# Layer 0: score tiles and exponentials handed over by halves of 512 columns

## What was changed

In layer 0 the semaphore that tells that scores are ready (`t_ps`) and the one that tells that an exponential is done (`exp_ok`) now count halves of 512 columns and not tiles of 1024. TensorE signals after each half of a score tile, ScalarE runs one exponential for each half and signals after each, and TensorE waits for the matching half before it overwrites that half of `ps_t` and before it weighs with that half of `prob`. The other users of the two semaphores wait for the same points as before, counted in halves.

```diff
--- before.py
+++ after.py
@@ -390,7 +390,7 @@
 
                 def begin_pair(kind, mb, s):
                     if not (kind == "first" and s == 0):
-                        wait(sp, t_ps, mb * 2 * S + 2 * S + 2 * s)
+                        wait(sp, t_ps, (mb * 2 * S + 2 * S + 2 * s) * NH)
                         load_second_keys(s // NT, 1)
                     first_operands(kind, mb, s)
 
@@ -659,7 +659,7 @@
                         free(kind, mb, unit)
                         (mean if unit[0] == "lm" else variance)(mb, unit[1], ps_f[BANK[kind, unit]][:])
 
-                def scores(mb, s, j):
+                def scores(kind, mb, s, j):
                     u, t = s // NT, s % NT
                     v = u % 2
                     it, ss = mb * PAIRS + PAIRS + u, mb * S + S + s
@@ -670,13 +670,15 @@
                         pe.wait_ge(mx_in, it * 32 + 32)
                     if j == 0 and t == 4:
                         pe.wait_ge(kb_in[1], it * 32 + 32)
-                    wait(pe, exp_ok, mb * 2 * S + 2 * S + 2 * s + j)
                     own = slice(t * P, (t + 1) * P)
                     for g in range(NH):
+
+                        if not (kind == "first" and s == 0 and j == 0):
+                            pe.wait_ge(exp_ok, (mb * 2 * S + 2 * S + 2 * s + j - 1) * NH + g + 1)
                         pe.matmul(halves(ps_t, g), ka[v][:, j, own], halves(qa[v][:, j], g), start=True, stop=False)
                         mm = pe.matmul(halves(ps_t, g), kb[0:D + 6, j, own], halves(qb[v][0:D + 6, j], g),
                                        start=False, stop=True)
-                    mm.then_inc(t_ps, 1)
+                        mm.then_inc(t_ps, 1)
 
                 def search(it, u, i):
 
@@ -705,8 +707,8 @@
                         wait(pe, stage_ok, mb * PAIRS + PAIRS + u)
                     if u == 0:
                         pe.wait_ge(v_ok, mb * NT + NT + t + 1)
-                    pe.wait_ge(exp_ok, mb * 2 * S + 2 * S + 2 * s + 2)
                     for g in range(NH):
+                        pe.wait_ge(exp_ok, (mb * 2 * S + 2 * S + 2 * s + 1) * NH + g + 1)
                         for j in range(2):
                             mm = pe.matmul(halves(ps_o[D * j:D * j + D], g), vt[:, t, u * P + D * j:u * P + D * j + D],
                                            halves(prob[SLOT[2 * s + j]], g), start=t == 0, stop=t == NT - 1)
@@ -737,7 +739,7 @@
                                 weigh(mb - 1, S - 1)
 
                     three = None not in tiles
-                    scores(mb, s, 0)
+                    scores(kind, mb, s, 0)
                     extra(kind, mb, s)
                     if t == NT - 1 and ahead(kind, u):
                         turn_maxima(it + 1)
@@ -753,12 +755,12 @@
                         if kind != "last" and s == EXCITE_AT:
                             excite(mb + 2)
                         weigh_before()
-                        scores(mb, s, 1)
+                        scores(kind, mb, s, 1)
                         search_at(1)
                         filler(kind, mb, s, 1)
                         search_at(2)
                     else:
-                        scores(mb, s, 1)
+                        scores(kind, mb, s, 1)
                         search_at(1)
                         weigh_before()
                         search_at(2)
@@ -808,7 +810,7 @@
                 for k in (0, 1):
                     tail_project(k, range(CC - 1))
                 sums(last - 1)
-                pe.wait_ge(exp_ok, last * TILES)
+                pe.wait_ge(exp_ok, last * TILES * NH)
                 for k in (2, 3):
                     tail_project(k, range(CC - 1))
                 pe.wait_ge(zc_ok, last)
@@ -881,10 +883,11 @@
                 def exps(mb, s, j):
                     i = 2 * s + j
                     before = SLOT_BEFORE[i]
-                    act.wait_ge(t_ps, mb * 2 * S + 2 * S + i + 1)
                     wait(act, o_ps, mb * S + S + before // 2 + 1)
                     wait(act, zacc_ok, mb * 2 * S + 2 * S + before + 1)
-                    act.activation(prob[SLOT[i]][:], ps_t[:], ACT.Exp).then_inc(exp_ok, 1)
+                    for g in range(NH):
+                        act.wait_ge(t_ps, (mb * 2 * S + 2 * S + i) * NH + g + 1)
+                        act.activation(halves(prob[SLOT[i]], g), halves(ps_t, g), ACT.Exp).then_inc(exp_ok, 1)
 
                 def maxima_rows(it):
                     act.wait_ge(tr_ps, it + 1)
@@ -1370,7 +1373,7 @@
                         wait(pool, z_ps, mb * PAIRS + PAIRS + s // NT)
                     else:
                         pool.wait_ge(zacc_ok, i - 1)
-                    pool.wait_ge(exp_ok, i + 1)
+                    pool.wait_ge(exp_ok, (i + 1) * NH)
                     if t == 0:
                         pool.tensor_tensor(zacc[j][:], prob[SLOT[2 * s + j]][:], ones[:, 0:1].broadcast_to([P, N]),
                                            ALU.mult).then_inc(zacc_ok, 1)
```

## The program it belongs to

```python
# x: (8, 512, 32, 32); N = 1024 tokens, heads = 8, d = 64
xf = (x * cw[:, :, None, None]).reshape(B, C, N).transpose(0, 2, 1)   # cw: squeeze-excite gate
Q = heads_split(xf @ Wq.T + bq)
K = heads_split(xf @ Wk.T + bk)
V = heads_split(xf @ Wv.T + bv)
scores = jnp.einsum('bhnd,bhmd->bhnm', Q, K) / d ** 0.5
bias = (1.0 - mf[:, :, :, None] * mf[:, :, None, :]) * NEG            # mf: spatial mask
w = jax.nn.softmax(scores + bias, axis=-1)
attn = jnp.einsum('bhnm,bhmd->bhnd', w, V)
y = _layernorm(xf + attn @ Wo.T + bo, gamma, beta)
# layer 1: a second attention, a two-layer MLP with Mish, and a residual
```

## Baseline

| what | value |
|---|---|
| time, median of three runs | 3863.88 us (3862.81 to 3867.01) |
| the profiled execution: own time, and its span | 3864.68 us, 3862.9 us |
| busy share of the span: PE, DVE, ACT, POOL | 95%, 55%, 50%, 49% |
| layer 0's score matmuls, first to last | 123.8 to 2232.4 us |
| ACT exponentials of layer 0: count, each | 512, 1.03 us |
| PE idle ahead of the scores, ended by an exponential, 150 to 1870 us | 3.5 us |
| the same, 2125 to 2180 us | 5.9 us |
| the same, 2180 to 2240 us | 10.2 us |
| DVE busy and POOL busy, 2125 to 2180 us | 20.60 us, 46.44 us |

### One profiled run, no edit

The page is one execution under the profiler, slowest core; times in us unless marked ns, Lnnn a source line. Parts: engine busy times, 40 slices in busy tenths (PEclk is TensorE's granted clock), DMA queues, the critical chain, the costliest instruction groups (busy, mean ns, idle before and its releaser), DMA issues. The chain is left out here.

```text
span 3862.9 us, 49410 instructions
## 1 busy us (share of the span) xinstructions
PE 3663.4 (95%) x14840; PEld 2134.0 (55%) x14840; DVE 2133.4 (55%) x2742; ACT 1949.2 (50%) x2831; POOL 1895.8 (49%) x1023
## 2 busy tenths in 40 slices
PE   4889999999999999999999768999999999999997
PEld 3546555556566565565565324455555555555554
DVE  4454463543644644635533225686868686868676
ACT  1233445454454454454544533575757575757565
POOL 0366687687687786886877830031313030303030
PEclk7999999999999999999999889999999999999999
DMA  6354535444454556354454123345444454636352
GB/s 213 89 152 143 172 102 161 154 128 154 135 178 124 141 155 182 98 166 154 126 154 110 46 95 87 82 127 159 137 148 148 137 174 119 196 102 200 98 159 90
DMA packets 250134, 530.42 MB, mean 137 GB/s; under 512 B 45264, under 2 KB 51024, under 8 KB 247792
## 3 DMA queue, kind: packets, MB, share of 16 engines
q1 hardware_dynamic: 249840, 526.82, 46.2%
HBM read 326.65 MB, written 115.34 MB: 114 GB/s over the span
## 5 line engine op out<-in xcount | busy, mean ns | idle before, releaser
L1378 POOL TENSOR_TENSOR zacc<-zacc,prob 128x1024 f32<-128x1024 f32 x448 | 1071.2, 2396 | 275.0 <-ACT prob L887 274.4
L887 ACT ACTIVATE prob<-ps_t 128x1024 f32<-128x1024 f32 x512 | 524.9, 1025 | 1011.9 <-PE ps_o L711 502.9
L1201 DVE TENSOR_REDUCE nmax<-ps_s 128x1 f32<-128x1024 f32 x512 | 626.4, 1224 | 737.4 <-PE ps_s L695 736.6
L1953 ACT ACTIVATE prob<-ps_s,nmax 128x1024 f32<-128x1024 f32 x512 | 569.6, 1113 | 505.7 <-DVE nmax L2082 502.9
L2082 DVE TENSOR_REDUCE nmax<-ps_s 128x1 f32<-128x1024 f32 x512 | 602.5, 1218 | 230.0 <-PE ps_s L1773 214.8
L1785 PE MATMUL ps_o<-prob,vs 128*64 128x512 f32 x2048 | 499.6, 609 | 5.2 <-DVE vs L2093 4.5
L711 PE MATMUL ps_o<-prob,vt 128*64 128x512 f32 x2048 | 501.4, 611 | 1.1 <-ACT prob L887 1.1
L676 PE MATMUL ps_t<-qa,ka 128*128 128x512 f32 x1024 | 459.3, 449 | 29.9 <-ACT prob L887 19.6
L677 PE MATMUL ps_t<-qb,kb 70*128 70x512 f32 x1024 | 409.3, 400 | 0.0
L695 PE MATMUL ps_s<-ka,qa 128*128 128x512 f32 x1024 | 351.7, 425 | 33.4 <-DMA ka<-mask_rows 21.0
L2261 POOL TENSOR_TENSOR al<-stage,ah 128x1024 fp32r<-128x1024 f32 x32 | 76.1, 2378 | 602.7 <-ACT ah L2001 602.7
(11 more groups left out here) (236 smaller groups left out, 5311.0 us busy)
## 6 DMA issues: line engine op xcount, KB each, us to landing
wm<-split_weights SPq DMA_DIRECT2D x114, 512.0 KB, 4.4
split_queries_keys<-sh SPq DMA_DIRECT2D x128, 256.0 KB, 2.0
split_queries_keys<-sl SPq DMA_DIRECT2D x128, 256.0 KB, 2.2
wqk<-split_qk_weights SPq DMA_DIRECT2D x60, 512.0 KB, 4.3
xraw<-in_x SPq DMA_DIRECT2D x8, 2048.0 KB, 7.6
qa<-split_queries_keys SPq DMA_DIRECT2D x32, 512.0 KB
ka<-split_queries_keys SPq DMA_DIRECT2D x32, 512.0 KB
qb<-split_queries_keys SPq DMA_DIRECT2D x32, 512.0 KB
```

The source lines that it names most:

```text
L887: act.activation(prob[SLOT[i]][:], ps_t[:], ACT.Exp).then_inc(exp_ok, 1)
L1201: dve.tensor_reduce(nmax[:, at:at + 1], ps_s[:], AX_X, ALU.max, negate=True).then_inc(max_ok, 1)
L1378: pool.tensor_tensor(zacc[j][:], zacc[j][:], prob[SLOT[2 * s + j]][:], ALU.add).then_inc(zacc_ok, 1)
L1953: act.activation(prob[SLOT[i + j]][:], ps_s[j][:], ACT.Exp, bias=nmax[:, n:n + 1], accum_out=zsum[:, n:n + 1]).then_inc(exp_ok, 1)
```

## A guess before measuring

The prediction took TensorE to bound layer 0, with only its waits for exponentials to gain. Gains of 1.5, 4.5 and 1 us sum to 7 us, so 3863.9 - 7 = 3857 us, between 3848 and 3868.

## Timing with the edit

New time over old: 1.0037, so close to no change.

The changed kernel takes 3883.08 us, median of five runs (3874.73 to 3884.74), against 3863.88 us (3862.81 to 3867.01); the medians lie 19.2 us apart, and the comparison of all runs gives a ratio of 1.0037 with a 95% interval of 1.0025 to 1.0048. It is slower by over 0.2%, which the prediction gave a chance of 0.17. The profiled execution took 3874.73 us with a span of 3872.9 us, 10.0 us over the 3862.9 us of before.

A forecast was written before the change was run, and what follows sets the result against it.

The forecast's parts named there:

- TensorE bounds layer 0: Middle of layer 0's loop: TensorE is busy 496.7 of 500 us, ScalarE 236.6; only 19.6 us of waits can be gained.
- the price for ScalarE: Layer 0's exponentials: two 512-column activations of 0.62 us replace one of 1.03 us, 512 times, costing ScalarE 108 us.
- 7 us of these waits close: Layer 0's score matmuls: of 19.6 us waiting for exponentials, 7 us return, as each half-buffer comes free 0.88 us earlier.
- 1.5 of 3.5 us before 1870 us: Early layer 0, before 1870 us: of 3.5 us that TensorE waits for exponentials, 1.5 us come back.
- 4.5 of 5.9 between 2125 and 2180: Layer 0, 2125 to 2180 us: GpSimd has 8.6 us idle in 55, so 4.5 of 5.9 us return.
- 1 of 10.2 behind it: Layer 0 after 2180 us: GpSimd's running sums hold the probability tiles, so only 1 of 10.2 us returns.
- the next step: Layer 0's closed waits were counted as time saved: 7 us taken straight off 3863.9 us.
- this limit for the waits behind 2180 us: End of layer 0: GpSimd, busy 52.2 of 55 us, holds probability tiles with its running sums; 1 us of gain expected.
- The strongest way to the other side: Layer 0's score and weighing groups: 768 extra waits at 0.03 us cost 23 us, giving 3880 us; slower had chance 0.17.
- all the change can do lies in TensorE's waits for exponentials: Layer 0: no matmul is added or removed, so the gain can come only from 19.6 us of waits ahead of scores.

## Review

### Why the prediction was wrong

The main cause of the measured outcome is where the change puts the code of another layer. It adds 65 instructions to TensorE's program in layer 0, and they move the start of layer 1's loop (1702 instructions) onto the last instruction of a block of 256, the piece in which code is fetched. TensorE then stands still at each of the 5 jumps back, 11.2 us in sum. Layer 1, whose code is the same, took 1563.5 us in the profile after and 1553.0 before; the whole profiled execution grew by 10.0 us.

Four runs show it. The kernel before with 65 idle instructions between the layers, and no halves, took 3871.0 us, and the changed kernel on the same chip 3871.3 us: 1.0023 and 1.0025 times the kernel before there. On another chip, where the kernel before took 3862.1 us, the kernel before with 66 took 3860.2 us, without a stall. And the changed kernel with six idle instructions took 3857.7 us there: the loss is gone with all the halves still in place.

- The prediction said that TensorE bounds layer 0 and that the change can gain there only what TensorE waits for exponentials. For layer 0 the runs agree: the wait fell from 19.6 to 10.0 us. How it falls is seen in the last image, where the next score matmul stood idle for 0.51 us before and starts without idle time at such a place after, while the exponential of the second half still runs. Before, and then after:

```profile
2155.67 0.50 PE L676 MATMUL ps_t<-qa,ka 128*128 128x512 f32 x1 [0.51 <-ACT prob L887]
```

```profile
2155.20 1.08 ACT L890 ACTIVATE prob<-ps_t 128x512 f32<-128x512 f32 x2
2155.84 0.50 PE L678 MATMUL ps_t<-qa,ka 128*128 128x512 f32 x1
```

- It put the price for ScalarE at 108 us, from 0.62 us for each activation of 512 columns. Two of them took 1.08 us together, one of 1024 columns 1.02, and ScalarE's busy time in them grew by 30.3 us. The size was off by a factor of 3.6, on an engine that had the time.

- It foresaw that 7 us of these waits close: 1.5 of 3.5 us before 1870 us, 4.5 of 5.9 between 2125 and 2180, and 1 of 10.2 behind it, where GpSimd's running sums hold the probability tiles. Measured were 3.5, 4.8 and 1.3 us, so the waits closed as forecast and a little more. What failed is the next step, which took a closed wait for time saved: layer 0 became 0.3 us shorter. The time came back as other waits. After 2180 us some waits for an exponential shrank (1.11 to 0.30, 1.21 to 0.40 us), but at the end of one pair of heads TensorE waited 4.05 us for GpSimd's running sums where it had waited 2.97, and later a score tile stood idle 5.18 us where it had been 2.84, since ScalarE waited for GpSimd to release a probability tile. Before, and then after:

```profile
2226.06 0.80 PE L676 MATMUL ps_t<-qa,ka 128*128 128x512 f32 x1 [2.84 <-ACT prob L887]
```

```profile
2224.01 1.08 ACT L890 ACTIVATE prob<-ps_t 128x512 f32<-128x512 f32 x2 [5.98 <-POOL zacc L1381]
...
2224.66 0.79 PE L678 MATMUL ps_t<-qa,ka 128*128 128x512 f32 x1 [5.18 <-ACT prob L890]
```

The prediction saw this limit for the waits behind 2180 us, and took the waits ahead of them as if nothing stood behind them. There the time went to transfers: the waits for keys with their mask rows and for projection weights grew from 13.5 to 20.7 us, and they are longer in every profile of a kernel with halves (16.3 us or more) than in any without (13.5 us or less). Why was not tested. The changed kernel with six instructions added and the kernel before with 71, neither of which fetches code in layer 1's loop, took 3857.7 and 3857.5 us on one chip: the halves are worth nothing that these runs can measure. That 3857.7 us is also the time that was forecast is luck, since the kernel without halves gets there too.

- The strongest way to the other side was named as 768 extra waits that break the flow of matmuls at 0.03 us each, 3880 us. No run shows that price. The measured time came near it by luck, for the mechanism was another: TensorE was busy 990.5 us between 500 and 1500 us where it had been 994.1, and the waits for keys and projection weights alone grew by 4.3 us there, so nothing is left for broken flow; layer 0 as a whole lost nothing.

- The step that failed, and that makes the kernel slower, is the sentence that all the change can do lies in TensorE's waits for exponentials. It counted neither the 65 instructions as code nor layer 1, whose code was the same and whose place wasn't: 10.5 us there.

What stays open: three of the five runs of the changed kernel lay at 3883 to 3885 us, 8 to 10 us above its profiled one, and none of those has a profile. Those three set its median, so the stalls at the jumps explain some 10 to 11 of the 19.2 us between the medians, and the rest has no cause here. On the second chip the same kernel took 3871.3 us, 10.9 us above the kernel before. The changed kernel with 192 instructions added, which fetches code in its loop but doesn't stall at the jumps, took 3871.9 us, 9.8 above the kernel before; 5.8 us of it is a longer wait between the layers, and 4 us aren't explained. Kernels whose loop fetches its code had 5.3 to 10.9 us of waits for weights in layer 1 in their profiles, those whose loop doesn't 0.5 to 3.4 us; that the one causes the other wasn't tested.

### What to carry to other kernels

Before a small gain is put down to a change, look for matmuls behind a loop's jump that stand idle with "issue" as the cause, also in stages that the change doesn't touch. The number of code fetches in the page helps only in part: it was 146 both before and after the change, with and without the stalls, and 101 where layer 1's loop fetched nothing (5 times 9 fetches less). A few idle instructions, in a place where the engine waits anyway, tell the effect of the code's place from that of the change; 71 of them cost nothing that could be measured here, 192 some 6 us. And a closed wait is time saved only if nothing stands right behind it: where another engine was busy nine tenths of the time, it was the next wait, here 4.05 us for 2.97 and 5.18 for 2.84.

### What the runs showed of the hardware

- A loop of 1702 TensorE instructions that starts on the first instruction of a block of 256 made no code fetches at all after its first iteration; moved one instruction earlier, it made 9 in each iteration and stalled at each jump: 0.9992 against 1.0023 times the kernel before. The blocks touched are 7 and 8, and that they change with one instruction is how the place in the block is known. The Trainium skill (Runtime: NRT & Kernel Launch, section Instruction fetch mechanics) gives TensorE room for 2048 instructions. By that figure, which is 8 blocks, and if one block is fetched ahead, 7 blocks fit and 8 don't; the fetch counts of all eight profiles agree with it (101 or 146, and 147 in the longest program), the block fetched ahead is inferred. The same section calls prefetch purely sequential and speaks of a window of two blocks, with no cache that profits from locality. The loop of 7 blocks without a fetch differs from that, and the measurement decides.
- A jump whose target must be fetched took 3.3 to 3.8 us in layer 1, in all five kernels whose loop makes fetches there, and 0.2 us in the three whose loop makes none. It needn't cost anything: in each of the eight profiles the last matmul queued ahead of the jump started 4.4 us after it, and in the kernel before, where 66 instructions of the target's block are left (counted back from the changed kernel's one), the first matmul behind the jump started 0.23 us after that. In the changed kernel the target's block was asked for 1.04 us after the jump, the next one only 4.13 us after it, and that fetch took 1.36 us. With a single instruction left in the target's block TensorE had nothing to do meanwhile, and its next matmul started 2.3 us after the last. That the second fetch is what it waited for is read from these times.
- Two activations of 128x512 back to back took 1.08 us, one of 128x1024 1.02 us.
